# Reordering one step of an attention layer: maxima ahead of residual and store on SyncE, layer norm ahead of the first collection on GpSimd

## The chip, the cores and the metric

The kernel runs on one core of a Trainium2 chip. The metric is the device time of one execution in microseconds. The kernel before took 4000.13 us, the median of three runs (3997.33 to 4007.99).

## The reference

The input is 8 images of 512 channels and 32 x 32 pixels, in fp32. Two layers follow one another; the change touches only the first.

```python
# layer 0, per image; xf is N x C with N = 1024, C = 512, 8 heads of 64 channels
mask = upsampled(pooled(sigmoid(conv1x1(x, Wsp))) > 0.5)        # per head and pixel
cw   = sigmoid(relu(mean(x) @ Wse1.T) @ Wse2.T)                 # channel weights
xf   = x * cw
Q, K, V = xf @ Wq.T + bq, xf @ Wk.T + bk, xf @ Wv.T + bv
w    = softmax(Q K.T / 8 + (1 - mf mf.T) * -1e9)
attn = (w V) @ Wo.T + bo
y    = layernorm(xf + attn, gamma, beta)                         # over the 512 channels
# layer 1: attention with a softmax over the other axis, two 1x1 convolutions with a mish, plus y
```

## The kernel before

Layer 0 works in **passes**, one for each image: the first pass is written out, six run as a loop (`Fori`), the last is written out again. A pass has 32 **steps**. Eight steps make one group, which is a pair of heads; a step handles 128 of the 1024 keys for both heads of the pair. On each engine the program is a list in the order of the steps, written out by hand, and each engine runs its list strictly in order, waiting on semaphores. `s` is the step in the pass, `t` is the step in its group, `u` the group.

In a step TensorE makes the transposed scores of the first head into `ps_t` (L655, L656), some product for a later use (a query/key or value product L564, or the output projection L609), the weighted values of the step before (L690), and the scores of the second head. It also searches, in steps 1 to 6 of a group, for the row maxima of the next group (L674), which VectorE reduces (L1149). The first search waits for the operands `qa` and `ka` of the next group. ScalarE takes the exponential of each score tile into one of three tiles `prob` (L855), and GpSimd collects them: it adds each to `zacc` (L1298; L1295 for the first of a group), for the softmax sums. The first collection of a group waits for `z_ps`, the sums of the group before (L698).

The row maxima enter the scores as two more rows of the operand `qb`: in the last step of a group they are turned on TensorE (L679), split by ScalarE and VectorE into a high and a low part (L860, L1154), and `load_maxima` on SyncE sends both by DMA into `qb` (L351). The first scores of the next group wait for these rows.

All DMAs are issued by SyncE, in one list. In a step it may send the second half of the keys (`load_second_keys`, L343 and L345), the operands of the next group (`first_operands`, from L331 on, in the first step of a group), the residual x of the image (`load_residual`, L300, in steps 7 and 9), the finished halves of the layer's output (`store_y`, L305, in steps 26 and 31, each waiting for its last chunk, `fin_ok`), the mask's grid (L365) and more. In the kernel before, `load_maxima` stands behind the residual and the store within its step.

The layer norm of an image runs in the pass after its attention, over 512 channels as two halves `g` of 512 pixels, each in four chunks `o`. The projections come in steps 8 to 15 (unit k = 4g + o), VectorE adds each to the residual (L1142, one step later). GpSimd adds up the chunks (`total`, L1309); TensorE spreads the mean (L629) at steps 13 and 17 (`MEAN_AT`); VectorE subtracts it (L1166); ScalarE squares; GpSimd adds the squares (`square_sum`, L1320); TensorE spreads the variance (L633) at steps 18 and 24 (`VAR_AT`); ScalarE and GpSimd make the inverse root (`root_of`, `root`, L914 to L929, L1326, L1340); GpSimd multiplies it onto each chunk (`normal`, L1344) and ScalarE scales it (`finish`, L935). The tile `scale` is shared by both halves, so ScalarE's second root waits for the fourth chunk of the first half.

GpSimd's step before was: a refinement of the inverse sums (in two steps of a group), sums of squares and `root_of`, the first collection, then `total`, `root` and `normal`, then in one step of a group a weight split, then the second collection.

## Time and profile before

| | |
|---|---|
| median of three runs | 4000.13 us |
| the profiled execution | 4011.05 us, its span 4009.1 us |
| TensorE (PE) busy | 3689.6 us, 92% of the span |
| VectorE (DVE) | 2162.1 us, 54% |
| ScalarE (ACT) | 1951.3 us, 49% |
| GpSimd (POOL) | 1864.7 us, 47% |
| TensorE's mean granted clock | 0.966 of full speed |

Layer 0 starts its first scores 125.23 us after the span's start and ends its last at 2351.72; layer 1 takes most of the rest. A row of the timeline is: start and duration in us, engine, line, operation, what it writes and reads, count, and in brackets how long the engine had been idle before and what it waited for. A `q` behind an engine's name is its sequencer: for SyncE every row is an issue of a DMA, and its duration is the issue's, not the transfer's. In the views of stretches each row is: the stretch from start to end, its length, the busy time of each engine with its number of instructions, the mean granted clock of TensorE, the share of the DMA engines, and GB/s; the last row has sum and mean of all stretches asked for.

### The profile page before, as it was taken

To read this page: it belongs to the slowest core of one execution; us is meant where nothing else is said; L and a number is where in the kernel's file an instruction comes from. 1 tells how busy PE (TensorE), PEld (TensorE's weight loads), DVE (VectorE), ACT (ScalarE), POOL (GpSimd) and SP (SyncE) were. 2 spreads that over 40 slices of the span, in tenths; PEclk is the share of its full clock that TensorE was granted. 3 is DMA by queue.
4 is the path that set the end of the run, shared out by engine and by line. 5 is a ranking of instruction groups with operands and counts; after the bars stand their busy time and mean duration, and the time that the engine had idled before them with its cause. 6 is when DMAs were issued, how large, how long until landed. Compare 5 with 4: busy or idle time off the path is not lost. (4 is left out here: it accounts for less than half of the span.)

```text
span 4009.1 us, 49352 instructions
## 1 busy us (share of the span) xinstructions
PE 3689.6 (92%) x14816; PEld 2151.1 (54%) x14816; DVE 2162.1 (54%) x2762; ACT 1951.3 (49%) x2831; POOL 1864.7 (47%) x1015
## 2 busy tenths in 40 slices
PE   4989999999999999998999865899999999999997
PEld 3546555556555465465555423455555555555554
DVE  4454453543634544443533522677777676868676
ACT  1234444444443453443444443556666575657564
POOL 0356686676676675674775862012122131303030
PEclk8999999999999999999999986999999999999998
DMA  6355435444454453454344213336363545546352
GB/s 205 95 143 150 149 107 145 150 135 128 131 164 119 136 159 115 125 153 134 113 152 137 54 34 124 89 85 202 93 190 111 166 126 151 159 126 198 99 159 79
DMA packets 249876, 530.39 MB, mean 132 GB/s; under 512 B 45008, under 2 KB 50768, under 8 KB 247536
## 3 DMA queue, kind: packets, MB, share of 16 engines
q1 hardware_dynamic: 249584, 526.81, 44.8%
q8 instruction: 145, 2.38, 0.3%
q14 instruction: 147, 1.20, 0.1%
HBM read 326.65 MB, written 115.34 MB: 110 GB/s over the span
## 5 line engine op out<-in xcount | busy, mean ns | idle before, releaser
L1298 POOL TENSOR_TENSOR zacc<-zacc,prob 128x1024 f32<-128x1024 f32 x448 | 1080.5, 2414 | 352.9 <-ACT prob L855 352.4
L855 ACT ACTIVATE prob<-ps_t 128x1024 f32<-128x1024 f32 x512 | 525.0, 1025 | 1110.4 <-PE ps_t L656 593.6
L1149 DVE TENSOR_REDUCE nmax<-ps_s 128x1 f32<-128x1024 f32 x512 | 626.4, 1223 | 769.9 <-PE ps_s L674 768.6
L1862 ACT ACTIVATE prob<-ps_s,nmax 128x1024 f32<-128x1024 f32 x512 | 569.5, 1113 | 509.5 <-DVE nmax L1991 506.5
L1991 DVE TENSOR_REDUCE nmax<-ps_s 128x1 f32<-128x1024 f32 x512 | 602.5, 1218 | 236.1 <-PE ps_s L1693 220.7
L655 PE MATMUL ps_t<-qa,ka 128*128 128x512 f32 x1024 | 462.2, 451 | 103.1 <-DMA qb<-nrow_low 61.0
L1705 PE MATMUL ps_o<-prob,vs 128*64 128x512 f32 x2048 | 499.6, 609 | 5.1 <-DVE vs L2002 4.4
L690 PE MATMUL ps_o<-prob,vt 128*64 128x512 f32 x2048 | 501.9, 611 | 1.1 <-ACT prob L855 1.1
L656 PE MATMUL ps_t<-qb,kb 70*128 70x512 f32 x1024 | 412.6, 403 | 0.0
L674 PE MATMUL ps_s<-ka,qa 128*128 128x512 f32 x1024 | 351.6, 425 | 34.7 <-DVE nmax L1149 17.6
L655 PEld LDWEIGHTS ps_t<-qa,ka 128*128 128x128 f32 x1024 | 196.6, 192 | 312.5 <-issue 208.5
L2172 POOL TENSOR_TENSOR al<-stage,ah 128x1024 fp32r<-128x1024 f32 x32 | 76.1, 2378 | 605.8 <-ACT ah L1910 605.8
L564 PE MATMUL ps_f<-x0h,wqk 128*128 128x512 f32 x960 | 351.5, 407 | 2.4 <-DVE sl L1133 1.1
L1693 PE MATMUL ps_s<-qs,ks 128*128 128x512 f32 x1024 | 286.0, 397 | 29.0 <-ACT prob L1862 21.1
L1295 POOL TENSOR_TENSOR zacc<-prob,ones 128x1024 f32<-128x1024 f32 x64 | 120.5, 1895 | 385.0 <-PE ps_s L698 252.8
L674 PEld LDWEIGHTS ps_s<-ka,qa 128*128 128x128 f32 x1024 | 182.7, 192 | 194.4 <-DVE nmax L1149 137.5
L690 PEld LDWEIGHTS ps_o<-prob,vt 128*64 128x64 f32 x2048 | 125.2, 137 | 246.9 <-issue 231.2
L1705 PEld LDWEIGHTS ps_o<-prob,vs 128*64 128x64 f32 x2048 | 125.0, 136 | 245.6 <-issue 223.0
L1693 PEld LDWEIGHTS ps_s<-qs,ks 128*128 128x128 f32 x1024 | 189.2, 189 | 97.8 <-ACT prob L1862 46.7
L656 PEld LDWEIGHTS ps_t<-qb,kb 70*128 70x128 f32 x1024 | 197.8, 193 | 49.0 <-issue 15.3
L564 PEld LDWEIGHTS ps_f<-x0h,wqk 128*128 128x128 f32 x960 | 185.8, 194 | 59.8 <-issue 8.9
L609 PE MATMUL ps_f<-attn,wo 128*128 128x512 f32 x448 | 216.7, 607 | 0.0
(227 smaller groups left out, 5318.3 us busy)
## 6 DMA issues: line engine op xcount, KB each, us to landing
wm<-split_weights SPq DMA_DIRECT2D x114, 512.0 KB, 4.4
split_queries_keys<-sh SPq DMA_DIRECT2D x128, 256.0 KB, 2.0
split_queries_keys<-sl SPq DMA_DIRECT2D x128, 256.0 KB, 2.2
wqk<-split_qk_weights SPq DMA_DIRECT2D x60, 512.0 KB, 4.3
xraw<-in_x SPq DMA_DIRECT2D x8, 2048.0 KB, 7.8
qa<-split_queries_keys SPq DMA_DIRECT2D x32, 512.0 KB
ka<-split_queries_keys SPq DMA_DIRECT2D x32, 512.0 KB
qb<-split_queries_keys SPq DMA_DIRECT2D x32, 512.0 KB
```

The costliest lines, as they stand in the source:

```text
L564: mm = pe.matmul(dst, w, m, start=c == 0 and n == 0, stop=c == CC - 1 and n == 2)
L655: pe.matmul(halves(ps_t, g), ka[v][:, j, own], halves(qa[v][:, j], g), start=True, stop=False)
L656: mm = pe.matmul(halves(ps_t, g), kb[0:D + 6, j, own], halves(qb[v][0:D + 6, j], g), start=False, stop=True)
L674: mm = pe.matmul(halves(ps_s, g), qa[v][:, j, own], halves(ka[v][:, j], g), start=True, stop=True)
L690: mm = pe.matmul(halves(ps_o[D * j:D * j + D], g), vt[:, t, u * P + D * j:u * P + D * j + D], halves(prob[SLOT[2 * s + j]], g), start=t == ...
L855: act.activation(prob[SLOT[i]][:], ps_t[:], ACT.Exp).then_inc(exp_ok, 1)
L1149: dve.tensor_reduce(nmax[:, at:at + 1], ps_s[:], AX_X, ALU.max, negate=True).then_inc(max_ok, 1)
L1298: pool.tensor_tensor(zacc[j][:], zacc[j][:], prob[SLOT[2 * s + j]][:], ALU.add).then_inc(zacc_ok, 1)
L1693: mm = pe.matmul(halves(ps_s[j], g), ks[j][:, t * P:(t + 1) * P], halves(qs[u % 2][j], g), start=True, stop=True)
L1705: mm = pe.matmul(halves(ps_o[D * j:D * j + D], g), vs[:, t % 2, j, :], halves(prob[SLOT[2 * s + j]], g), start=t == 0, stop=t == NT - 1)
L1862: act.activation(prob[SLOT[i + j]][:], ps_s[j][:], ACT.Exp, bias=nmax[:, n:n + 1], accum_out=zsum[:, n:n + 1]).then_inc(exp_ok, 1)
L1991: dve.tensor_reduce(nmax[:, n:n + 1], ps_s[j][:], AX_X, ALU.max, negate=True).then_inc(max_ok, 1)
```

## The change

SyncE's list: in the last step of a group `load_maxima` now comes ahead of that step's residual load and store, where it came behind both. Nothing else on SyncE moves.

GpSimd's list: within a step, `total`, `square_sum`, `root_of`, `root` and `normal` now all come ahead of the first collection, in this order. The chunks of `normal` get a table of steps, `NORMAL_AT`: the first half stays in steps 21 to 24, the second goes from 27, 28, 29, 30 to 27, 28, 29, 29. ScalarE's `finish` follows one step after each, as before, so its last chunk moves from step 31 to 30.

```diff
+        NORMAL_AT = (21, 22, 23, 24), (27, 28, 29, 29)
...
@@ SyncE, step
+                    if t == NT - 1 and ahead(kind, u):
+                        load_maxima(it + 1, nxt)
                     if kind == "last" and s == 9:
...
                                 sp.wait_ge(fin_ok, mb * UNITS + g * CC + CC)
                                 store_y(mb, g)
-                    if t == NT - 1 and ahead(kind, u):
-                        load_maxima(it + 1, nxt)
...
@@ ScalarE, step
-                            if s - VAR_AT[g] - 4 in range(CC):
-                                finish(mb, g, s - VAR_AT[g] - 4)
+                            for o in range(CC):
+                                if s == NORMAL_AT[g][o] + 1:
+                                    finish(mb, g, o)
...
@@ GpSimd, step
                     if kind != "first":
+                        if s - 9 in range(UNITS) and (s - 9) % CC:
+                            total(mb, s - 9)
                         for g, o, at in ((0, 1, 15), (0, 2, 16), (0, 3, 17), (1, 1, 21), (1, 2, 22), (1, 3, 23)):
                             if s == at:
                                 square_sum(mb, g, o)
-                        if s - 1 in VAR_AT:
-                            root_of(mb, VAR_AT.index(s - 1))
-                    collect(kind, mb, s, 0)
-                    if kind != "first":
-                        if s - 9 in range(UNITS) and (s - 9) % CC:
-                            total(mb, s - 9)
                         for g in range(NH):
+                            if s == VAR_AT[g] + 1:
+                                root_of(mb, g)
                             if s == VAR_AT[g] + 2:
                                 root(mb, g)
-                            if s - VAR_AT[g] - 3 in range(CC):
-                                normal(mb, g, s - VAR_AT[g] - 3)
+                            for o in range(CC):
+                                if s == NORMAL_AT[g][o]:
+                                    normal(mb, g, o)
+                    collect(kind, mb, s, 0)
```

## Rows read from the trace of the kernel before

**Rows 1.** Waits of TensorE: who waited for whom, total us, times, longest us.

```profile
PE ps_t L655 <- DMA qb<-nrow_low: 61.0, 14, 6.3
...
PE ps_f L629 <- POOL tot L1309: 19.8, 8, 4.4
...
PE ps_s L674 <- DMA ka<-mask_rows: 17.1, 7, 9.2
```

**Rows 2.** Six-pass stretches: steps 31-0-1 (sum), 7-9 (two, sum), 17 (one, sum), 25 (sum).

```profile
sum 187.96, PE 149.68 PEld 86.84 DVE 26.99 ACT 82.06 POOL 83.31; mean PE 24.95 PEld 14.47 DVE 4.50 ACT 13.68 POOL 13.89
...
1019.96:1047.29 27.33, 25.28 (x107) 13.11 (x106) 8.92 (x12) 12.53 (x18) 13.66 (x7) 1.00 0.82 233
...
1591.22:1623.66 32.44, 30.15 (x107) 15.13 (x105) 9.18 (x12) 12.53 (x18) 13.67 (x7) 0.84 0.83 252
...
sum 176.80, PE 161.60 PEld 81.89 DVE 53.74 ACT 75.16 POOL 81.93; mean PE 26.93 PEld 13.65 DVE 8.96 ACT 12.53 POOL 13.66
...
541.78:553.08 11.30, 9.07 (x38) 5.26 (x35) 4.46 (x6) 4.03 (x7) 9.62 (x6) 1.00 0.60 152
...
sum 72.30, PE 58.90 PEld 33.97 DVE 26.74 ACT 24.15 POOL 57.68; mean PE 9.82 PEld 5.66 DVE 4.46 ACT 4.02 POOL 9.61
...
sum 73.77, PE 56.27 PEld 37.14 DVE 11.85 ACT 48.14 POOL 65.16; mean PE 9.38 PEld 6.19 DVE 1.97 ACT 8.02 POOL 10.86
```

**Rows 3.** Stretches of the first pass: step 31, steps 31-0-1 into the loop, step 25.

```profile
385.89:392.75 6.86, 6.86 (x31) 4.13 (x30) 3.44 (x3) 2.95 (x5) 4.15 (x3) 1.00 0.02 5
385.89:409.16 23.27, 22.89 (x99) 13.16 (x97) 4.66 (x4) 13.12 (x17) 14.30 (x7) 1.00 0.58 126
...
336.32:344.79 8.47, 8.20 (x36) 4.88 (x33) 1.98 (x2) 4.26 (x6) 7.76 (x4) 1.00 1.01 259
```

**Rows 4.** Timeline of SyncE at the end of a loop pass.

```profile
1238.20 0.67 SPq L305 DMA_DIRECT2D layer_out<-yt  x1
...
1239.59 1.34 SPq L351 DMA_DIRECT2D qb<-nrow_low  x1
...
1245.59 1.28 SPq L331 DMA_DIRECT2D qa<-split_queries_keys  x2
```

**Rows 5.** Timeline of SyncE where the loop is left.

```profile
2102.14 1.35 SPq L351 DMA_DIRECT2D qb<-nrow_low  x1
...
2105.03 1.30 SPq L331 DMA_DIRECT2D qa<-split_queries_keys  x2
```

**Rows 6.** Timeline, SyncE and TensorE: entry into the loop; TensorE's search in a step 9.

```profile
389.11 0.59 SPq L351 DMA_DIRECT2D qb<-nrow_low  x1
...
392.67 1.28 SPq L331 DMA_DIRECT2D qa<-split_queries_keys  x2
...
406.55 0.73 PE L674 MATMUL ps_s<-ka,qa 128*128 128x512 f32 x2 [0.38 <-DMA ka<-mask_rows]
...
1044.64 0.63 PE L674 MATMUL ps_s<-ka,qa 128*128 128x512 f32 x2
```

**Rows 7.** Timeline of SyncE in steps 7 and 8 of a loop pass.

```profile
1023.07 0.69 SPq L300 DMA_DIRECT2D yt<-in_x  x1
1023.90 0.55 SPq L351 DMA_DIRECT2D qb<-nrow_high  x1
...
1029.28 1.29 SPq L331 DMA_DIRECT2D qa<-split_queries_keys  x2
```

**Rows 8.** Timeline of GpSimd at the end of a step 16.

```profile
1108.14 1.89 POOL L1295 TENSOR_TENSOR zacc<-prob,ones 128x1024 f32<-128x1024 f32 x1 [3.90 <-PE ps_s L698]
1109.99 1.26 POOL L1309 TENSOR_TENSOR tot<-tot,yt 128x512 f32<-128x512 f32 x1
```

**Rows 9.** Timeline of ScalarE and TensorE in steps 24 and 25.

```profile
1181.71 0.63 ACT L914 ACTIVATE scale<-sq 128x512 f32<-128x512 f32 x1 [3.00 <-POOL yt L1344]
...
1185.60 0.50 PE L655 MATMUL ps_t<-qa,ka 128*128 128x512 f32 x1 [2.92 <-ACT prob L855]
```

**Rows 10.** Timeline of GpSimd in a step 10.

```profile
1053.29 1.26 POOL L1309 TENSOR_TENSOR tot<-yt 128x512 f32<-128x512 f32 x1 [1.27 <-DVE yt L1142]
```

## The prediction

> **What bounds the kernel now.** I read the list of waits first, for TensorE alone, because it is busy 92% of the span and every microsecond of it that is idle counts. Layer 0 has three waits that this change can touch: the score product waiting for the second row of the maxima (61.0 us in 14 times, at most 6.3), the search waiting for operands that come by DMA (17.1 us in 7), and the mean product waiting for GpSimd's total (19.8 us in 8) [rows 1]. Gone through one by one in TensorE's timeline, the 14 waits for the maxima are six at the end of step 31 (5.9 to 6.3 us each, 37 us), six at the end of step 7 (2.1 to 3.4, 15 us), and two in the prologue and the first pass, which the change does not reach. Then I cut the six passes around each place into stretches and added them up [rows 2], and looked for the same steps without such a wait, for what they should cost [rows 3]. The reader should see two things there. Steps 31, 0 and 1 take 187.96 us in six passes, 31.3 each, where the one crossing without that wait took 23.27. And a wait can cost more than its own length: steps 7 to 9 took 27.33 us in one pass at a granted clock of 1.00, and 32.44 in another at a mean of 0.84, though the wait in it was about as long.
>
> **The maxima at step 31.** Today SyncE waits until 1238.20 for the last finished chunk, issues the store of 1 MB, and only then the two rows of maxima [rows 4]. Where no store stands in front, the second row is issued from 389.11 to 389.70, 3.8 us after step 31 begins at 385.89, and TensorE goes on without waiting, after 6.86 us [rows 3, 6]. So the wait of 6.2 us goes. What is late next are the operands of the next search, because they are in the same queue. At the end of a loop pass SyncE has 4.66 us between the end of its last issue (1240.93) and the first query operand (1245.59) [rows 4]; where the loop is left instead, 1.54 us (2103.49 to 2105.03) [rows 5]: jumping back costs SyncE 3.1 us. The new order at a jump: both rows issued at 3.8, the store 0.8 with its gap, then 4.66: the operands are issued 9.3 us after step 31 begins, 2.4 after step 0 begins. They arrive 13.88 us after their issue: in the crossing into the loop they were issued at 392.67, and the search, which had waited 0.38 for them, started at 406.55 [rows 6]. TensorE wants them 13.42 us after step 0 begins (406.55 - 0.38 - 392.75). So they come at 16.3, a new wait of 2.9 us. The stretch without any wait is 22.89 us, TensorE's busy time in that row [rows 3]; with the new wait it is 25.8, and 0.7 for the clock: a wait of 2.92 at step 25 cost 1.2 on top of itself (below), one of 2.05 at step 7 nothing. That is 26.5 against 31.4 in five passes, 24.7 us. At the exit from the loop there is no jump; the operands are issued when the scores are done, near the start of step 0 as at 392.67, but the store is half under way. I charge 1 us for it (bounds 0 and 2.5, the latter about what 1 MB in front of the maxima costs at step 7 today) and 0.4 for a fetch that is 0.4 late anyhow: 24.3 against 31.0, 6.7 us. Together **31 us** of a possible 50 (187.96 less six times 22.89).
>
> **The maxima at step 7.** The residual's load takes one issue slot, 0.83 us (1023.07 to 1023.90) [rows 7], and the maxima then arrive behind 1 MB in the DMA engines. Steps 7 to 9 without the wait are 25.28 us, TensorE's busy time in the pass at full clock (27.33 less 2.05) [rows 2]. Everything that SyncE does after the maxima moves back by the slot: the operands are issued 9.3 us after step 7 begins (1029.28 against 1019.96) [rows 2, 7], then 10.1. They arrive 13.88 later, at 24.0. TensorE reads them at 1044.64, 24.7 after the step's begin [rows 6], and without the wait of 2.05 at 22.6. New wait 1.4 us; with 0.2 for the clock the stretch is 26.9 against 29.5 (176.80 through 6): 2.6 us, six times, **16 us**. The residual itself is two slots late and its first reader, ScalarE, needs it only at the end of step 8.
>
> **GpSimd ahead of its first collection.** In the first step of each group of eight (16 and 24 here) the first collection cannot begin until the sums of the group before are out: at step 16 GpSimd sits idle 3.90 us, does that collection, and only then the total that the mean needs, 1109.99 to 1111.25 [rows 8]. Its input had been there before. With the total in front it lies inside that idle time, and the mean's wait of 2.23 goes. Step 17 is then 9.07 us, the busy time of the pass at full clock (11.30 less 2.23); six times that is 54.4 against 72.30 [rows 2]: **18 us**. At step 24 the same holds for the last normalised chunk of the first half: ScalarE waits 3.00 us for it before the second root, its exponential comes that much later, and TensorE idles 2.92 [rows 9]. With the chunk ahead of the collection all this is 3.0 us earlier, which covers the 2.92 by little; I take it as gone. Step 25 then costs 8.20, as in the first pass (8.47 less 0.27 of idle time) [rows 3], for 12.30 today; 49.2 against 73.77 [rows 2]: **25 us**. The operands could become the next wait here too, since the first pass waited its 0.27 for them; but the full passes have a mean or variance product more in front of that search, 9.07 - 8.20 = 0.9 us. Bounds 0 and 0.3, taken at 0. The last pass has both places once more, at the price of the bare waits, 2.23 + 2.92: **5 us**. What moves and does not pay: the other totals, the sums of squares, the roots, the chunks of steps 21 to 23 and 27 to 29. They change places with a collection on the same engine, 1.26 us against 2.37, and the reader of a freed probability tile is three tiles further on. The chunk that moves up to step 29 is what lets the store at step 31 go without waiting.
>
> **The sum.** 31 + 16 + 18 + 25 + 5 = 95 us. The profiled execution took 4011.05 us (span 4009.1), 10.9 over the median of the runs; I take the same 95 from the median: 4000.13 - 95 = **3905 us**.
>
> **Rivals.** *The jump shows on TensorE.* Today it is under the wait of 6.2. If it cost TensorE what it costs SyncE, 3.1 in five passes, 16 us come back: 3921. For it: SyncE's rows. Against: TensorE's sequencer meets the jump early in step 31 and has the rest of the step to fetch in. The rule stands in the Trainium skill, "Runtime: NRT & Kernel Launch", section "Instruction fetch mechanics": a taken branch to code outside the loaded window must fetch its target first; SyncE's 3.1 us agree with it, no row shows TensorE's share. *The operands are in time*: nothing new is waited for at steps 1 and 9, as if free of collisions they came sooner. Then the 3.6, the 1.4 and the 1.6 do not arise, 5 x 3.6 + 1.4 + 6 x 1.6 = 29 us more: 3876. Against: 13.88 is the fetch with an otherwise empty queue. *SyncE's half only shifts its wait*: operands so late behind store and residual that steps 1 and 9 give back all 47; GpSimd's half stays, 48: 3952. For it: 1 MB now moves directly in front of them. *No gain at step 24*, because the exponential there comes from TensorE's own product: 25 less, 3930. *Slower:* GpSimd waits at the head of a step for an input, collections end late, and ScalarE, with three probability tiles, stands still and TensorE with it. The place is step 10: the total there waits for VectorE until 1053.29 even now, 1.27 idle [rows 10]; the first collection would follow it and end about 1056.9, and ScalarE needs that tile back in the second half of step 11, some 4 us later. It decides where inputs come over 4 us later than now. If each of the 16 moved totals, roots and chunks of a pass then held the chain for its own 1.27, seven passes lose 142, less the 95: 4047.
>
> **How the numbers follow.** The forecast holds 54% (own range 3890 to 3922), the jump on TensorE 8%, operands in time 14%, only shifted waits 12%, no gain at step 24 7%, slower 3%, and 2% for no change at all. The range 3872 to 3938 takes in the forecast, the jump, the lost step 24 and the early operands, and leaves out the shifted waits and the two cases of no gain. A measurement of this kernel tells 0.3%, 12 us, from no change; faster by more 95%, same 2%, slower 3%.
>
> **What would show it.** Right: maxima issued under 4 us into step 31, ahead of the store; no idle time before the scores at steps 0 and 8; a new wait of 2 to 3 us for operands in step 1 of five passes and about 1.4 in step 9; step 17 under 9.3 us and step 25 under 8.6; GpSimd's total and chunk before the collection at steps 16 and 24. Wrong: a wait of TensorE for its own instructions at the jump, exponentials waiting for a collection in steps 10 to 15 or 27 to 30, or operands more than 14.5 us after their issue.

## The result and the profile after

The changed kernel takes 3950.26 us (median of 4 runs, 3948.47 to 3953.46); the kernel before took 4002.72 beside it on the same chip. The ratio is 0.987, with a 95% interval of 0.9853 to 0.9887: faster by some 52 us, where 95 were forecast; 3950 lies outside the range of 3872 to 3938. The profiled executions, 4011.05 before and 3948.47 after, lie 62.6 apart, and that is the difference which the traces can take apart. One execution of e5_no_jump took 4187.72 us at a granted clock of 0.835, and that kernel's median below leaves it out.

First the list of TensorE's waits after (us in all, times, longest), for the same partners as in [rows 1]. The change adds lines to the program, so the line numbers here are one or two higher than before, in some experiments more.

```profile
PE ps_s L675 <- DMA ka<-mask_rows: 42.8, 17, 7.9
PE ps_t L656 <- ACT prob L856: 32.0, 29, 4.3
...
PE ps_s L675 <- DVE nmax L1151: 23.2, 21, 2.0
...
PE ps_t L656 <- DMA qb<-nrow_low: 8.6, 2, 5.4
...
PE ps_f L630 <- POOL tot L1311: 4.4, 1, 4.4
```

The wait for the maxima fell from 61.0 us to 8.6, and the mean product's wait for GpSimd's total from 19.8 to 4.4: both went as planned. But the search's wait for its operands grew from 17.1 to 42.8, and that for VectorE's reduction (`nmax`) from 17.6 to 23.2: the six passes show 1.7 each in step 11, where there was none, and no longer the 0.8 to 1.1 each that they had in step 10.

Next the stretches of the six passes after, cut as in [rows 2]. In order: two of steps 31-0-1 and their sum, two of steps 7 to 9 and their sum, then the sums of steps 10, 11, 17 and 25.

```profile
1205.80:1234.06 28.26, 24.37 (x98) 14.34 (x97) 4.50 (x4) 13.31 (x18) 16.07 (x8) 0.94 0.56 144
...
2035.33:2060.06 24.73, 23.09 (x99) 13.14 (x98) 4.50 (x4) 13.67 (x18) 15.56 (x8) 1.00 0.65 162
sum 165.45, PE 144.69 PEld 84.40 DVE 26.97 ACT 80.79 POOL 95.89; mean PE 24.12 PEld 14.07 DVE 4.49 ACT 13.47 POOL 15.98
...
1001.92:1029.24 27.32, 25.42 (x106) 13.02 (x105) 8.92 (x12) 13.12 (x18) 15.85 (x8) 1.00 0.76 205
...
1829.23:1858.56 29.33, 27.11 (x106) 13.60 (x105) 8.91 (x12) 13.12 (x18) 16.05 (x8) 0.94 0.79 223
sum 172.16, PE 160.22 PEld 81.11 DVE 53.48 ACT 78.72 POOL 96.08; mean PE 26.70 PEld 13.52 DVE 8.91 ACT 13.12 POOL 16.01
...
sum 50.73, PE 49.60 PEld 24.15 DVE 42.27 ACT 17.57 POOL 18.19; mean PE 8.27 PEld 4.02 DVE 7.04 ACT 2.93 POOL 3.03
...
sum 64.29, PE 54.15 PEld 26.95 DVE 58.16 ACT 21.87 POOL 39.18; mean PE 9.02 PEld 4.49 DVE 9.69 ACT 3.65 POOL 6.53
...
sum 52.79, PE 52.79 PEld 32.02 DVE 26.72 ACT 24.17 POOL 50.44; mean PE 8.80 PEld 5.34 DVE 4.45 ACT 4.03 POOL 8.41
...
sum 47.70, PE 47.70 PEld 29.79 DVE 11.85 ACT 40.58 POOL 46.12; mean PE 7.95 PEld 4.96 DVE 1.98 ACT 6.76 POOL 7.69
```

The kernel before has two sums here that the forecast did not look at, steps 10 and 11 of the six passes:

```profile
sum 54.25, PE 48.97 PEld 23.65 DVE 45.95 ACT 25.23 POOL 44.95; mean PE 8.16 PEld 3.94 DVE 7.66 ACT 4.21 POOL 7.49
...
sum 52.59, PE 52.59 PEld 27.12 DVE 45.65 ACT 17.86 POOL 26.87; mean PE 8.77 PEld 4.52 DVE 7.61 ACT 2.98 POOL 4.48
```

Set beside the forecast, in us of gain:

| place | forecast | from the traces |
|---|---|---|
| steps 31-0-1 | 31 | 187.96 - 165.45 = 22.5 |
| steps 7 to 9 | 16 | 176.80 - 172.16 = 4.6 |
| step 17 | 18 | 72.30 - 52.79 = 19.5 |
| step 25 | 25 | 73.77 - 47.70 = 26.1 |
| last pass | 5 | 227.51 - 232.79 = -5.3 |
| step 10 | 0 | 54.25 - 50.73 = 3.5 |
| step 11 | 0 | 52.59 - 64.29 = -11.7 |
| all else | 0 | 3.4 |
| sum | 95 | 62.6 |

So two terms held, one came to three quarters and one to under a third of its size, one had the wrong sign, and one loss was not seen at all. The rows below show where those that failed come from.

**The edge of the loop.** SyncE after, at the end of a pass; step 31 begins at 1205.80 and step 0 at 1212.7.

```profile
1209.12 0.59 SPq L352 DMA_DIRECT2D qb<-nrow_low  x1
1209.94 0.92 SPq L306 DMA_DIRECT2D layer_out<-yt  x1
1215.15 0.28 SPq L344 DMA_DIRECT2D kb<-split_queries_keys  x1
...
1216.32 1.29 SPq L332 DMA_DIRECT2D qa<-split_queries_keys  x2
```

The maxima go out ahead of the store, in time (issue done 3.9 us after the step began; 3.8 was forecast). But from the end of the store's issue (1210.86) to the next issue 4.29 us pass, and the operands go 10.5 us after step 31 began, not 9.3. ScalarE jumps back at the same time. Its rows after, then the same place before and in the kernel e1_gpsimd_half (below), where the store goes 3.5 us sooner in the step:

```profile
1211.59 1.02 ACT L856 ACTIVATE prob<-ps_t 128x1024 f32<-128x1024 f32 x1 [3.48 <-PE ps_t L657]
1216.17 1.28 ACT L1030 ACT_TABLE_LOAD   x1 [3.55 <-issue]
```
```profile
1239.13 1.28 ACT L1028 ACT_TABLE_LOAD   x1 [0.96 <-issue]
1246.19 1.02 ACT L855 ACTIVATE prob<-ps_t 128x1024 f32<-128x1024 f32 x1 [5.77 <-PE ps_t L656]
```
```profile
1213.72 1.28 ACT L1030 ACT_TABLE_LOAD   x1 [1.65 <-issue]
```

The load of a table is the first thing in the loop's body. ScalarE came to it 3.55 us after its last work in the changed kernel, 0.96 before and 1.65 in e1_gpsimd_half. In the branch instructions' own rows, ScalarE's way back to the head takes 4.2 to 4.6 us in the five jumps after and 2.4 to 2.6 in e1_gpsimd_half; SyncE's takes 4.0 to 4.2 after, 2.8 to 3.25 before and 2.5 to 2.6 in e1_gpsimd_half. TensorE's branch itself, after, in ns (least, median, most; the least is the exit, where it does not jump):

```profile
L769 PEldq COMPARE_BRANCH  x6: 83/3514/3918, 658.2 to 2038.0; - x6
```

This one is hidden: in the pass shown it begins at 1208.47, the matmuls queued ahead of it run on meanwhile, and TensorE's sequencer is back in the loop at 1211.88, 0.8 us before step 0 begins. ScalarE's jump, 2.5 us before the change, was covered then too: the exponential had to wait 5.77 us for the scores. After, it is the scores that wait for the exponential. TensorE after, in steps 0 and 1, then 9, then 11:

```profile
1218.54 0.50 PE L656 MATMUL ps_t<-qa,ka 128*128 128x512 f32 x1 [1.40 <-ACT prob L856]
...
1230.17 1.22 PE L675 MATMUL ps_s<-ka,qa 128*128 128x512 f32 x2 [2.49 <-DMA ka<-mask_rows]
...
1026.50 0.73 PE L675 MATMUL ps_s<-ka,qa 128*128 128x512 f32 x2 [1.90 <-DMA ka<-mask_rows]
...
1043.95 0.73 PE L675 MATMUL ps_s<-ka,qa 128*128 128x512 f32 x2 [1.69 <-DVE nmax L1151]
```

Step 0 waits 1.40 for the exponential and step 1 waits 2.49 for operands; together with 1.5 us of lower clock (busy 24.37 us in a stretch that takes 22.89 at full clock [rows 3]) that is 28.3 us for this pass where 26.5 were forecast.

**Step 11.** GpSimd and VectorE after, in steps 10 and 11 (these begin at 1029.24 and 1037.65):

```profile
1034.65 1.27 POOL L1311 TENSOR_TENSOR tot<-yt 128x512 f32<-128x512 f32 x1 [5.18 <-DVE yt L1144]
1035.88 4.70 POOL L1300 TENSOR_TENSOR zacc<-zacc,prob 128x1024 f32<-128x1024 f32 x2
```
```profile
1038.48 2.21 DVE L1109 TENSOR_SCALAR cells<-cells 8x28 f32<-8x28 f32 x2
...
1042.69 1.20 DVE L1151 TENSOR_REDUCE nmax<-ps_s 128x1 f32<-128x1024 f32 x1
```
```profile
1057.11 0.25 DVE L1107 TENSOR_SCALAR cells<-cells 8x28 f32<-8x28 f32 x2
```

At the head of step 10 GpSimd now stands 5.18 us waiting for VectorE's sum, does the total, and only then the two collections that had been due, back to back from 1035.88 to 1040.58. Just then VectorE has a pair of small operations on the mask (8 partitions, 28 and 21 elements): the pair took 0.25 us before and takes 2.21 now. All of the difference is in the first of the two, which took 0.17 us and takes 2.13, from 1038.48 to 1040.61, where GpSimd's second collection ends at 1040.58. The reduction behind them comes late, and the search waits 1.69 for it. These waits are 10.2 of the 11.7 us at step 11, TensorE's longer busy time the rest. Step 10 in turn gains its 3.5 us because its own wait for the reduction is gone.

**The last pass** (from its step 2 to the last score): the stretch before, the stretch after, and VectorE's division `stage<-stage,zi` that runs from step 23 into step 24 of each; then GpSimd's first collection of step 24 before, and after with the chunk in front of it; last, TensorE's waits at steps 17 and 25 after.

```profile
2124.21:2351.72 227.51, 202.16 (x744) 102.37 (x742) 96.69 (x74) 105.31 (x135) 178.93 (x96) 0.97 0.28 79
```
```profile
2060.06:2292.85 232.79, 205.24 (x744) 104.08 (x742) 98.80 (x74) 105.94 (x136) 179.22 (x95) 0.95 0.28 82
```
```profile
2295.51 9.70 DVE L1160 TENSOR_TENSOR stage<-stage,zi 128x1024 f32<-128x1024 f32 x1
```
```profile
2232.10 10.94 DVE L1162 TENSOR_TENSOR stage<-stage,zi 128x1024 f32<-128x1024 f32 x1
```
```profile
2305.44 1.89 POOL L1295 TENSOR_TENSOR zacc<-prob,ones 128x1024 f32<-128x1024 f32 x1 [1.31 <-PE ps_s L698]
```
```profile
2240.69 1.27 POOL L1346 TENSOR_TENSOR yt<-yt,scale 128x512 f32<-128x512 f32 x1
2242.03 2.76 POOL L1297 TENSOR_TENSOR zacc<-prob,ones 128x1024 f32<-128x1024 f32 x1
```
```profile
2189.06 1.16 PE L675 MATMUL ps_s<-ka,qa 128*128 128x512 f32 x2 [3.16 <-DMA ka<-mask_rows]
...
2245.19 0.79 PE L656 MATMUL ps_t<-qa,ka 128*128 128x512 f32 x1 [3.26 <-ACT prob L856]
```

The division is not slow by itself: one group earlier the same operation takes 1.20 us. Here it stands beside a stream of GpSimd's work, and in all 14 traces it ends 1.08 or 1.09 us after GpSimd's first pause begins. Before, that pause is the 1.31 us ahead of the collection (from 2304.13). After, the chunk lies in it, GpSimd pauses only at 2241.96, and the division takes 10.94 us in place of 9.70. ScalarE stands on it, and the scores at step 25 wait 3.26 where they waited 2.02. In step 17 the total is early, but the search waits 3.16 for operands, where the mean had waited 2.06. The two waits make 2.3 us of the 5.3; the other 3.1 is TensorE's busy time (205.24 for 202.16), at a mean clock of 0.95 for 0.97.

### The profile page after: what moved, and what is told of

It reads as the page before. It is cut to its first block and busy times, and to the rows that moved or that the text cites. A ratio compares the mean times of both kernels' runs of the same rounds, so it can differ in the third digit from the quotient of the medians.

```text
span 3946.5 us, 49352 instructions
## 1 busy us (share of the span) xinstructions
PE 3676.1 (93%) x14816; PEld 2140.6 (54%) x14816; DVE 2177.8 (55%) x2762; ACT 1948.4 (49%) x2831; POOL 1863.5 (47%) x1015
## 5 line engine op out<-in xcount | busy, mean ns | idle before, releaser
L856 ACT ACTIVATE prob<-ps_t 128x1024 f32<-128x1024 f32 x512 | 524.5, 1024 | 1047.3 <-PE ps_t L657 517.1
L675 PE MATMUL ps_s<-ka,qa 128*128 128x512 f32 x1024 | 358.1, 431 | 65.9 <-DMA ka<-mask_rows 42.8
L565 PEld LDWEIGHTS ps_f<-x0h,wqk 128*128 128x128 f32 x960 | 181.5, 189 | 59.7 <-issue 10.3
```

The costliest lines, as they stand in the source:

```text
L565: mm = pe.matmul(dst, w, m, start=c == 0 and n == 0, stop=c == CC - 1 and n == 2)
L675: mm = pe.matmul(halves(ps_s, g), qa[v][:, j, own], halves(ka[v][:, j], g), start=True, stop=True)
L856: act.activation(prob[SLOT[i]][:], ps_t[:], ACT.Exp).then_inc(exp_ok, 1)
```

## The experiments

Each ran four to six times beside the kernel before, in three lots, whose medians of the kernel before were 4001.75, 3996.24 and 3996.75 us; ratios compare across the lots. "Waits" are those of TensorE in the profiled execution.

### The two halves

**e1_gpsimd_half**: SyncE's order as before, the rest as changed.

```diff
-                    if t == NT - 1 and ahead(kind, u):
-                        load_maxima(it + 1, nxt)
                     if kind == "last" and s == 9:
...
                                 store_y(mb, g)
+                    if t == NT - 1 and ahead(kind, u):
+                        load_maxima(it + 1, nxt)
```

> GpSimd's half of the change alone, with the chunks at steps 27, 28, 29, 29: SyncE sends the maxima behind residual and store again. Theory A: the 1.7 us that TensorE now waits in step 11 come from GpSimd's order (its two collections run back to back and hold the memory port while VectorE scales the mask's cells, 2.16 us for an operation of 0.16). Then step 11 stays at 10.7 us here, steps 17 and 25 stay at 8.8 and 7.95, steps 7 to 9 go back to about 29.5; the store of step 31 no longer waits, since the last chunk is done, so the maxima behind it are late by under 1 us. Total 3945 to 3965. Rival B: step 11 is late because SyncE's loads of step 7 and 8 slipped; then step 11 is 8.8 here and the total 3933 to 3950.

Measured: 3942.44 us, ratio 0.9843 (0.9825 to 0.9861). Steps 31-0-1 take 146.64 us in six passes, against 165.45 in the changed kernel: the store no longer waits for its chunk, and goes 0.6 us into step 31.

```profile
1205.87 0.67 SPq L306 DMA_DIRECT2D layer_out<-yt  x1
...
1208.60 0.80 SPq L352 DMA_DIRECT2D qb<-nrow_low  x1
1212.21 0.27 SPq L344 DMA_DIRECT2D kb<-split_queries_keys  x1
```
```profile
sum 146.64, PE 138.56 PEld 78.83 DVE 26.96 ACT 80.94 POOL 85.08; mean PE 23.09 PEld 13.14 DVE 4.49 ACT 13.49 POOL 14.18
```

The maxima are issued at the same 3.3 us into the step as in the changed kernel; 1.0 to 1.27 us of wait are left. The jump behind them is short, the operands go out near the start of step 0, and step 0 does not wait for ScalarE. Step 11 takes 12.36 us, not 10.7, with the same wait of 1.7 and more low clock: 74.17 us in six passes, where the kernel before has 52.59. So GpSimd's order makes the wait there, as Theory A had it.

**e2_sync_half**: GpSimd's old order, the table of steps and SyncE's order as changed.

```diff
-                        if s - 9 in range(UNITS) and (s - 9) % CC:
-                            total(mb, s - 9)
                         for g, o, at in ((0, 1, 15), ...):
...
                     collect(kind, mb, s, 0)
+                    if kind != "first":
+                        if s - 9 in range(UNITS) and (s - 9) % CC:
+                            total(mb, s - 9)
+                        ... (root and normal likewise)
```

> SyncE's half alone (maxima first, chunks at 27, 28, 29, 29), GpSimd with its first collection ahead again. Theory A: steps 17 and 25 back at about 12 and 12.3 us, step 11 back at 8.8, steps 31, 0 and 1 together about 28 in the loop and steps 7 to 9 about 28.7, as in the changed kernel: 27 us under the kernel before, 3975 (3965 to 3985). Rival B: step 11 stays at 10.7, 3987.

Measured: 3979.80 us, ratio 0.9945 (0.9927 to 0.9963). As Theory A had it: step 11 is back at 8.8 us without a wait, steps 17 and 25 keep theirs (2.2 and 2.9), step 0 waits 1.2 to 1.6 and step 1, in four of the five passes, 2.3 to 2.6, as in the changed kernel.

**e8_chunk_only**: of the change only the table of steps, so that the last chunk is finished in step 30.

```diff
+        NORMAL_AT = (21, 22, 23, 24), (27, 28, 29, 29)
...
-                            if s - VAR_AT[g] - 3 in range(CC):
-                                normal(mb, g, s - VAR_AT[g] - 3)
+                            for o in range(CC):
+                                if s == NORMAL_AT[g][o]:
+                                    normal(mb, g, o)
```

> The kernel before with one part of the change alone: the fourth chunk of the second half is normalised in step 29 and finished in step 30 (the table of steps), SyncE's and GpSimd's orders as before. Theory A (the store at step 31 waited for that chunk, and the maxima behind it with it): the store is issued under 1 us into step 31, the wait for the maxima at its end falls from 6.0 to 1.1 in six passes, 29 us: about 3972 us, so most of what the change wins at step 31 needs no new order on SyncE. Rival B (behind the collections the second chunk of step 29 comes too late, ScalarE finishes it at the end of step 30 or later): the store still goes 2 to 3 us into step 31, the wait stays 3 or more: 3985 or above.

Measured: 3966.22 us, ratio 0.9923 (0.9907 to 0.9938), 30 us faster than before, near Theory A's 3972. Steps 31-0-1:

```profile
sum 147.53, PE 138.88 PEld 78.84 DVE 26.98 ACT 81.54 POOL 86.02; mean PE 23.15 PEld 13.14 DVE 4.50 ACT 13.59 POOL 14.34
```

So the one line in the table is worth 40 us at this place, and SyncE's new order on top of it gives back: from e8_chunk_only to e2_sync_half the ratio rises by 0.0022, from e1_gpsimd_half to the changed kernel by 0.0027, some 9 to 11 us each time, with intervals that overlap a little. The traces say the same with more weight: 147.53 and 146.64 us for steps 31-0-1 without the new order, 163.79 and 165.45 with it.

### The edge of the loop

**e5_no_jump**: the changed kernel with the six passes written out.

```diff
-                with sp.Fori(0, B - 2) as mb:
+                for mb in range(B - 2):      # on all five engines
```

> The changed kernel with the six passes of layer 0's loop written out one behind the other on all five engines, so that no engine jumps back; order and work are the same. Theory A (the jump at the pass's edge is what makes step 0 wait 1.4 to 1.5 us for ScalarE's exponential and sends the operands 2.9 to 3.9 us into step 0): in the five passes the wait at step 0 is gone, the operands are issued within 0.3 us of step 0 as at the exit from the loop (0.23), the wait at step 1 falls from 2.5 to 1.6 or less; 1.5 + 0.9 + some 0.7 of clock, five times 3.1 = 16: about 3934 us. Rival B (the waits belong to the store and the order, or code written out has to be fetched as well and stalls somewhere else): 3945 to 3960, the same waits at steps 0 and 1, or new ones spread over the pass.

Measured: 3920.26 us, ratio 0.9819 (0.9803 to 0.9835). From the list of waits:

```profile
PE ps_t L656 <- ACT prob L856: 26.5, 24, 5.3
```

The five waits for the exponential are gone (29 became 24), those at step 1 fell to 0.96 to 1.68, and steps 31-0-1 take 145.34 us. Theory A holds: 20.1 us less at this place than in the changed kernel, where 16 were expected, and the ratio is 0.0051 lower, 20 us.

**e7_small_store**: the changed kernel, its store in step 31 cut to 64 KB. The other 120 partitions get a copy of x in step 20, so this kernel leaves out most of the second half of the layer's output in the six passes, and it has one transfer more there.

```diff
-                                store_y(mb, g)
+                                if kind == "full" and s == 31:
+                                    store_little(mb, g)      # y[..., 0:8, ...] of 128 partitions
+                                else:
+                                    store_y(mb, g)
+                    if kind == "full" and s == 20:
+                        sp.dma_start(y[one(mb), 8:P, :, HALF:N], x[one(mb), 8:P, :, HALF:N])...
```

> The changed kernel, but in the six passes the store in step 31 writes 8 of its 128 partitions (64 KB in place of 1 MB); the other 120 rows are filled with a copy of x in step 20, so the second half of the layer norm's output is wrong there. Order and number of issues around the jump are the same. Theory A (the 1 MB that is under way slows the engines' way back to the head of the loop, and the operands behind it): SyncE's way back falls from 4.0 to 2.6 us and ScalarE's from 4.4 to 2.5, as where the store went 4 us earlier (e1_gpsimd_half); the wait at step 0 falls from 1.5 to 0.3 or less, the operands are issued 1.4 us sooner and land in 13.4, the wait at step 1 falls from 2.5 to about 1; five times 1.3 + 1.5 + 0.5 of clock = 16: about 3934 us. Rival B (the two engines' jumps, 0.7 us apart, slow each other, whatever the store does): both stay at 4.0 and 4.4, the wait at step 0 stays 1.5, only the operands land 0.3 sooner: 3946 to 3950.

Measured: 3948.27 us, ratio 0.9877 (0.9861 to 0.9892). Neither theory as written: the time is Rival B's, ScalarE's jump is Theory A's. The waits for the exponential fell from 29 to 26, and those of the search for operands grew from 42.8 to 46.4 us. ScalarE's way back fell from between 4.2 and 4.6 us to between 2.5 and 3.4, and the wait at step 0 to 0.3 or none; so the store's bytes are what held it. SyncE's fell less, from between 4.0 and 4.2 to between 3.4 and 3.8, and the operands land as late as before, so step 1 waits 3.0 to 3.6 in place of 2.5: most of what step 0 no longer waits, step 1 does. Steps 31-0-1 take 162.46 us for 165.45, but step 11 takes 70.90 for 64.29, by low clock, so the time of the whole kernel says little of this place. What else holds SyncE's jump, ScalarE's jump 0.8 us behind it or the small store itself, stays open.

The profile lists fetches of instructions among the packets of the DMA queues. Around the edge, after, with the store under way:

```profile
DMA  0000020101000089999999999223000010134899
...
q8 instruction: 2, 0.03, 1.3%
q14 instruction: 4, 0.03, 0.9%
```

Six packets of instructions (2 and 4) were moved in that time, and the first line, the share of the DMA engines in slices of 0.25 us, stands at 8 to 9 tenths from 1211.5 to 1214.25, inside the time of both jumps (SyncE's from 1210.98 to 1215.03, ScalarE's from 1211.67 to 1216.11). Transfers beside a jump land late as well. The second row of the maxima (8 KB) takes 3.9 to 4.0 us to land at the five jumps of e9_mixed_order and 2.3 where that kernel leaves the loop. In e12_mixed_no_jump, the same order without the loop, it takes 2.4 in four of the six passes and 3.3 in two.

### Step 11 and the last pass

**e4_totals_back**: the changed kernel, but steps 10 to 15 of the six passes and the whole last pass with GpSimd's old order.

```diff
+                    early = kind == "full" and s >= 16
...
-                    if kind != "first":
+                    if kind != "first" and early:
                         ... (the layer norm's part)
                     collect(kind, mb, s, 0)
+                    if kind != "first" and not early:
+                        ... (total, root, normal)
```

> The changed kernel, but on GpSimd the totals of steps 10 to 15 stand behind the first collection again, and the whole last pass keeps the old order of GpSimd. Theory A: step 11 falls from 10.7 to 8.8 us, 12 us in six passes; in the last pass VectorE's product of step 23, 10.9 us long beside GpSimd's uninterrupted work, is 9.7 again and step 24 a microsecond shorter, while its step 17 keeps its wait for operands or gets the total's back. Total 3936 (3930 to 3942). Rival B: step 11 stays at 10.7, 3950.

Measured: 3933.61 us, ratio 0.9831 (0.9816 to 0.9846). Step 11 is 8.83 without a wait; the last pass is 228.49 us, and GpSimd's pause in it comes early enough that the division takes 8.47.

**e10_one_total_back**: of the six totals only that of step 10 behind the collection.

```diff
-                        if s - 9 in range(UNITS) and (s - 9) % CC:
+                        if s - 9 in range(UNITS) and (s - 9) % CC and s != 10:
                             total(mb, s - 9)
...
                     collect(kind, mb, s, 0)
+                    if kind != "first" and s == 10:
+                        total(mb, 1)
```

> The changed kernel with one of GpSimd's totals put back behind the first collection, that of step 10; the other five and all else as changed. Theory A (it waits for VectorE there, pushes two collections into the time of VectorE's small operations on the mask, and these hold up the maxima's reduction): step 11 falls from 10.71 to 8.8 us without a wait, step 10 grows by 0.45; six times 1.5 = 9: about 3940 us. Rival B (the totals of steps 11 to 15 do the same, or VectorE is held up whatever GpSimd does there): step 11 stays above 10: 3946 to 3952.

Measured: 3930.69 us, ratio 0.9838 (0.9814 to 0.9862). The first of the two small operations on the mask, over all eight images (us in all, mean ns of one), in the changed kernel and here, and the sum of step 11 here:

```profile
L1109 DVE TENSOR_SCALAR cells<-cells 8x28 f32<-8x28 f32 x8 | 13.2, 1651 | 0.3
```
```profile
L1109 DVE TENSOR_SCALAR cells<-cells 8x28 f32<-8x28 f32 x8 | 1.8, 227 | 0.3
...
sum 52.96, PE 52.96 PEld 27.01 DVE 46.80 ACT 18.62 POOL 27.71; mean PE 8.83 PEld 4.50 DVE 7.80 ACT 3.10 POOL 4.62
```

The total of step 10 was the whole loss at step 11: 64.29 became 52.96, against 52.59 before the change. Step 10 pays 2.8 for it (53.50 against 50.73), so the two steps together win 8.6.

### Steps 7 to 9, and versions that beat both

**e3_grid_behind**: the mask's grid, four DMAs of 2.8 us together on SyncE, behind the operands.

```diff
+                    if kind == "full" and s == 8:
+                        spread_gate(mb + 2)       # behind first_operands
...
-                        if s == 7:
+                        if kind == "first" and s == 7:
                             spread_gate(mb + 2)
```

> The changed kernel, but in the loop's passes the four DMAs of the mask's grid (2.8 us of issue) go out in step 8 behind the next group's operands, not in step 7 ahead of them. Theory A, its part on step 9: the operands are late by SyncE's issue time, since they arrive 13.9 us after it whatever is in front. Then they are issued near the start of step 8, arrive by 13.9, TensorE's wait of 2 us in step 9 goes and with it the fall of the clock; steps 7 to 9 take 25.3 us instead of 28.7, 20 us in six passes: 3929 (3922 to 3938). Rival: the DMA engines are the limit (the residual's 1 MB in front), operands arrive no sooner than 17 us after step 8 begins, 3945 to 3955; or the grid is late for VectorE and the wait moves to step 10.

Measured: 3945.07 us, ratio 0.9854 (0.9837 to 0.9871). At the place itself it does what was expected:

```profile
sum 161.79, PE 154.06 PEld 78.86 DVE 53.50 ACT 78.70 POOL 91.25; mean PE 25.68 PEld 13.14 DVE 8.92 ACT 13.12 POOL 15.21
```

161.79 us against 172.16: the wait at step 9 falls to 0.85 to 1.37 in five of six passes and most of the low clock goes with it. Of these 10 us 3 are given back in step 11 (67.55 against 64.29, same wait, lower clock in two passes) and 3 in the last pass. The median falls by 5 where 21 were expected, which this kernel's own spread (3936.56 to 3951.75) does not tell from nothing: half of the size did not come at the place itself, and what did come is not shown in the time.

**e6_totals_back_old_sync** puts e1's order of SyncE and e4's of GpSimd together.

> The changed kernel with SyncE's old order (residual and store ahead of the maxima) and, on GpSimd, the totals of steps 10 to 15 and all of the last pass in the old order (as in e4_totals_back). Theory A (the two corrections add up): from 3942.4 of e1_gpsimd_half, step 11 comes down from 12.36 to 8.8 (21 us in six passes), step 10 gets 0.45 longer (3), the last pass 3 to 5 shorter: about 3920 us, 13 below e4_totals_back; the waits are 1.1 for the maxima at step 31 and 2 to 3 at step 7, none at steps 1, 9 and 11. Rival B (the 1.65 of step 11 that is low clock and no wait moves to another step): 10 of the 21 come back: about 3930 to 3934, no better than e4_totals_back.

Measured: 3918.11 us, ratio 0.9806 (0.9791 to 0.9821): the corrections add up, and Theory A's 3920 holds.

**e9_mixed_order**: e6_totals_back_old_sync, but maxima ahead of the residual in step 7 alone, and the grid behind the operands.

```diff
-                    if t == NT - 1 and ahead(kind, u):
+                    if t == NT - 1 and s < 24 and ahead(kind, u):
                         load_maxima(it + 1, nxt)
...
                                 store_y(mb, g)
+                    if s == 31 and ahead(kind, u):
+                        load_maxima(it + 1, nxt)
```

> From e6_totals_back_old_sync (GpSimd's totals of steps 10 to 15 and its last pass in the old order, store ahead of the maxima in step 31): in step 7 alone the maxima go ahead of the residual, and in the six passes the mask's grid, four DMAs, goes behind the operands in step 8. Theory A (what SyncE's new order is worth depends on what follows it: in step 7 no jump follows, and without the grid in front the operands are out in time): steps 7 to 9 fall from 29.4 to 26.6 us (7.2, 9.55, some 9.9), six times 2.8 = 17: about 3901 us. Rival B (the low clock that this place has today only moves to steps 10 and 11): 3908 to 3918.

Measured: 3906.65 us, ratio 0.9776 (0.9753 to 0.9798). Steps 7 to 9 take 164.58 us, 12 less than the 176.73 of e6_totals_back_old_sync and 5 more than forecast, by low clock at step 9 in two passes. The time lies between the two theories, nearer to B's 3908; the steps speak for A, since 10 and 11 take 53.45 and 52.94 us (54.24 and 52.55 in e6_totals_back_old_sync), so the low clock did not move there.

**e11_earlier_store**: e9_mixed_order with the store a step earlier.

```diff
-        NORMAL_AT = (21, 22, 23, 24), (27, 28, 29, 29)
+        NORMAL_AT = (21, 22, 23, 24), (27, 27, 28, 28)
...
-                        for g, at in enumerate((26, 31)):
+                        for g, at in enumerate((26, 30)):
```

> e9_mixed_order with the chunks of the second half in steps 27, 27, 28, 28 and the store in step 30, a whole step ahead of the maxima. Theory A (the 1 MB of the store is what the maxima of step 31 still wait for, 1.1 us): that wait and those at step 1 are gone, five times 1.1 and some 2 for step 1: about 3894 us. Rival B (two chunks in one step hold up GpSimd's collections, and ScalarE with them): new waits for the exponential at steps 28 to 30, six times 2 or 3: 3910 to 3920.

Measured: 3906.64 us, ratio 0.9770 (0.9745 to 0.9795), the same as e9_mixed_order. The wait for the maxima did go (step 31 takes 6.87 us), and steps 28 to 30 took no harm. But the operands are issued when SyncE's jump is done, and now step 1 waits 1.3 to 1.8 for them: again a wait that only moved.

**e12_mixed_no_jump**: e9_mixed_order written out like e5_no_jump.

> e9_mixed_order with the six passes written out, without jumps. Theory A (with the store ahead of the maxima the jumps are over before TensorE wants anything from them; their price in the changed kernel came from the order): the same as e9_mixed_order within 6 us, about 3899. Rival B (the jumps cost TensorE, ScalarE or SyncE something at every edge whatever the order): 15 to 27 us less than e9_mixed_order, as between e5_no_jump and the changed kernel: 3875 to 3886.

Measured: 3894.14 us, ratio 0.9743 (0.9718 to 0.9767), the fastest, 12.5 us under e9_mixed_order. Between the two theories: the jump was hidden from ScalarE in that order, but not from the maxima, which land sooner without it (above), so that step 31 has no wait and takes 6.85 us in place of 8.0. That is half of the gain: steps 31-0-1 take 140.66 us for 146.57. The traces show another 6.1 in steps 7 to 9 (158.47 for 164.58), where there is no jump, so at the edge itself Theory A's 6 us holds.

## Why the prediction was wrong

The direction was right, and so were the two steps where an order on one engine is all there is: step 17 (18 forecast, 19.5 measured) and step 25 (25 and 26.1). Both places lost their wait to nothing, as the rows said they would. The failures follow, of 11.7, 10.3, 8.5 and 11.4 us in this order; against them stand 9.5 us of small gains that were not forecast (step 10, step 17, step 25 and all else).

- **"They change places with a collection on the same engine, 1.26 us against 2.37."** This step failed. It priced the moved totals by their own length and asked only whether a reader came too late on the probability tiles. The total of step 10 waits for its input (5.18 us), and the price was paid on a third engine: two collections run back to back and hold up a small operation of VectorE, 2.13 us for 0.17. Cost 11.7 us at step 11 (8.2 less what step 10 gains), shown by e10_one_total_back, where this one total alone brings it all back. The rival for "slower" named the place and the total's wait, but looked for the harm on ScalarE. The Trainium skill has a rule for it in "SBUF — State Buffer", section "Who interferes with whom": VectorE's `tensor_scalar` can use a pair of ports that it shares with GpSimd, and who issues first holds it for the whole instruction. The rows agree as far as they go, the small operation ends 0.03 us after the collection; that it is the port and not another thing that the two engines share, no run here shows.
- **"The last pass has both places once more"**: sign wrong, 5.3 lost for 5 gained. At step 17 the operands were the next thing late (3.16). At step 25 the forecast took GpSimd's idle time as free, but VectorE was using it: the division that ScalarE stands on gets done in GpSimd's pause, and the chunk moved into that pause (10.94 us for 9.70). With the old order in that pass e4_totals_back has 228.49 us, 4.3 less. The price of 2.92 was also taken from the full passes, where this pass showed 2.02.
- **"jumping back costs SyncE 3.1 us"**: the gain at steps 31-0-1 was 8.5 us under the forecast, some 1.6 in each pass that jumps. The jump was taken as a constant from rows in which the store had been issued 2.9 us ahead of the branch (1238.20 to 1241.06); with 1.0 us between them it takes 4.0, with 3.6 (e1_gpsimd_half) 2.6. And ScalarE's jump was not in the sum at all: 2.5 us, hidden before by a wait of 5.77, is 4.4 now and 1.4 of it show. e5_no_jump shows that these waits come with the jumps, e7_small_store that the bytes of the store lengthen ScalarE's. The rows of ScalarE, SyncE and TensorE agree with the rule that the forecast named from the Trainium skill, "Runtime: NRT & Kernel Launch", section "Instruction fetch mechanics". That no row shows TensorE's share was wrong: its branch takes 3.3 to 3.9 us in the trace of the kernel before too. The wait of 2.9 at step 1 came out as 2.49 only because step 0 had already waited 1.40.
- **"0.2 for the clock" at steps 7 to 9**: the mechanism was right (issue 10.7 us after step 7 began for a forecast of 10.1, search at 24.6 for 24.0, a wait of 1.90 for 1.4) and the size of what follows was off. Five of six passes had a mean granted clock of 0.94 to 0.95, that is some 1.7 us of longer matmuls (27.1 us busy for 25.42 in the pass at 1.00, which had the same wait). Over the kernels with the loop and the grid in its old place, the sum of steps 7 to 9 is 166.0 to 176.8 with the residual first (4 kernels, mean 173.5) and 164.4 to 172.2 with the maxima first (5 kernels, mean 167.8): about 6 us of gain, not 16. Single traces of one order differ by 11 here, so a gain read from two of them is worth little.
- **The median.** The terms came from a profiled execution 10.9 us above the median and were taken off the median whole. 62.6 between the profiles is 52 between the medians. Where the other 10 us lie is not shown, since one execution of each kernel was traced.

The rival "SyncE's half only shifts its wait" gave 3952, and the time is 3950. That it came so near is luck. Of the 47 us that it took away, 27 did come in the traces, and losses at step 11 and in the last pass and the 10 us between the profile and the median made up for most of them. Both the forecast and this rival credit the gain at step 31 to SyncE's new order. It belongs to the chunk: e8_chunk_only gets 40 us at the loop's edge with SyncE's old order, more than the 22.5 with both. The rest of the change without SyncE's new order is worth not 48 but 59 us (e1_gpsimd_half), although it loses 21.6 at step 11. The jump on TensorE, the other rival for that place, did not come: TensorE's jump is nearly as long as SyncE's, but it ends before step 0 needs it, and no wait there is its own.

## What to carry to other kernels

Where a wait stands behind a queue, look first for the one item in it that is late: the last chunk, a step earlier, gave more than the new order of the queue did. An instruction that may wait for its input does not belong ahead of regular work of its engine, even where that engine has idle time to spare, because the work behind it bunches and then runs against the other engines. Idle time of one engine may also be what another gets its work done in, as VectorE did here. A jump back is a transfer too: a large DMA under way made it longer on each engine whose jump was long.

## What the runs showed of the hardware

- A small VectorE operation (8 x 28) took 2.13 us beside a GpSimd addition and 0.17 without, and ended 0.03 us after the addition.
- VectorE's division of 128 x 1024 in the last pass took 10.9 to 11.0 us in the six kernels with GpSimd's new order there, 9.65 to 9.75 in seven of the eight with the old one and 8.47 in e4_totals_back. It did not get in between GpSimd's instructions that followed one another without a pause, and ended 1.08 or 1.09 us after the first pause began in all 14. Where the pause was only 0.08 us, GpSimd's next addition took 2.76 us in place of 1.90.
- A jump back cost SyncE 2.5 to 4.2 us and ScalarE 2.4 to 4.8 in layer 0's loop, both longest where the 1 MB store had been issued some 1 us ahead of SyncE's branch, and VectorE and GpSimd some 0.3; in layer 1's loop SyncE's takes 0.25 to 0.30 and VectorE's 2.8 to 3.2.
- TensorE's branch took 3.3 to 3.9 us at these jumps and 4.6 to 5.1 where the 1 MB store had been issued some 2 us ahead of it (e1_gpsimd_half, e6_totals_back_old_sync, e8_chunk_only, e9_mixed_order), 0.08 where it was not taken; matmuls queued ahead of it ran on, and no wait came of it.
- Six passes written out of a loop ran faster than the loop in both orders tried (ratios to the kernel before of 0.9819 for 0.987, and 0.9743 for 0.9776), and moved fewer instruction packets (88 and 121 in the two queues, for 145 and 147).
